# Two butterfly networks that take their layer norm in groups of four tiles

**Trace summary.** The page is one execution under the profiler, slowest core; times in us unless marked ns, Lnnn a source line. Parts: engine busy times, 40 slices in busy tenths (PEclk is TensorE's granted clock), DMA queues, the critical chain, the costliest instruction groups (busy, mean ns, idle before and its releaser), DMA issues. The chain is left out here.

```text
span 3491.4 us, 63399 instructions
## 1 busy us (share of the span) xinstructions
PE 2807.7 (80%) x22143; PEld 2023.7 (58%) x22143; DVE 2639.5 (76%) x4925; ACT 1692.3 (48%) x1742; POOL 1736.8 (50%) x1061
## 2 busy tenths in 40 slices
PE   4399999779889499999758977687877778766599
PEld 4399999656666399999637941232322323222498
DVE  7478778667777478778676667799998999888565
ACT  1033332223222133332232249999998999997132
POOL 4433333323332233333361049898997989995100
PEclk9999999879899699999858989999998999998799
DMA  5355555310110355555431000032130230313200
GB/s 206 129 180 171 183 178 169 124 31 29 40 37 22 103 178 171 183 177 168 132 92 36 0 31 1 13 67 61 26 73 18 63 67 19 73 39 74 65 25 25
DMA packets 241201, 303.79 MB, mean 87 GB/s; under 512 B 99012, under 2 KB 203752, under 8 KB 234984
## 3 DMA queue, kind: packets, MB, share of 16 engines
q1 hardware_dynamic: 214972, 246.06, 23.8%
q0 software_dynamic: 19456, 53.77, 4.6%
q10 hardware_dynamic: 6576, 1.37, 0.2%
HBM read 224.57 MB, written 72.37 MB: 85 GB/s over the span
## 5 line engine op out<-in xcount | busy, mean ns | idle before, releaser
L2207 ACT ACTIVATE window_pair<-window_pair,tables_offset 128x2048 f32<-128x2048 f32 x512 | 985.2, 1998 | 21.1 <-DVE window_pair L2317 16.1
L2119 PE MATMUL window_pW<-window_pair,tables_reduce 128*32 128x512 f32 x4096 | 556.8, 627 | 173.7 <-ACT window_pair L2207 140.3
L2317 DVE TENSOR_TENSOR window_pair<-window_feat,window_pB 128x1008 f32<-128x1008 f32 x512 | 607.1, 1194 | 53.6 <-PE window_pW L2119 52.7
L73 POOL TENSOR_TENSOR moe_experts_w2l<-moe_experts_w2s,moe_experts_w2h 128x2048 fp32r<-128x2048 f32 x64 | 294.5, 4602 | 581.4 <-DVE moe_experts_w2h L68 581.4
L2255 POOL TENSOR_TENSOR window_pair<-window_feat 128x1040 f32<-128x1040 f32 x256 | 512.6, 2023 | 77.6 <-PE window_pW L2119 77.4
L2255 POOL TENSOR_TENSOR window_pair<-window_feat_off,window_feat 128x1040 f32<-128x1040 f32 x256 | 515.5, 2034 | 39.1 <-PE window_pW L2119 25.9
L692 ACT ACTIVATE moe_experts_h<-moe_experts_pH,moe_experts_b1T 128x308 f32<-128x308 f32 x512 | 255.7, 518 | 422.1 <-PE moe_experts_pH L82 387.9
L68 DVE CAST moe_experts_hTh<-moe_experts_h 128x256 fp32r<-128x256 f32 x512 | 222.7, 435 | 195.3 <-ACT moe_experts_h L692 195.2
L80 PE MATMUL moe_experts_pH<-moe_experts_xTh,moe_experts_w1h 128*128 128x308 f32 x1024 | 318.9, 311 | 15.3 <-DVE moe_experts_xTl L73 15.3
L2119 PEld LDWEIGHTS window_pW<-window_pair,tables_reduce 128*32 128x32 f32 x4096 | 90.1, 110 | 388.8 <-ACT window_pair L2207 237.5
L81 PE MATMUL moe_experts_pH<-moe_experts_xTl,moe_experts_w1h 128*128 128x308 f32 x1024 | 311.8, 304 | 0.0
(11 more groups left out here) (346 smaller groups left out, 6081.4 us busy)
## 6 DMA issues: line engine op xcount, KB each, us to landing
moe_experts_w1s<-in_L_ffn_w_dram SPq DMA_DIRECT2D x64, 1024.0 KB, 5.0
moe_experts_w2s<-in_L_ffn_w_dram SPq DMA_DIRECT2D x64, 1024.0 KB, 5.4
window_wide<-window_band SPq DMA_DIRECT2D x64, 512.0 KB, 6.2
moe_experts_xr<-xe SPq DMA_DIRECT2D x64, 256.0 KB
ye<-moe_experts_yo POOLq DMA_DIRECT2D x64, 256.0 KB, 4.2
window_band<-window_prob SPq DMA_DIRECT2D x32, 512.0 KB, 4.4
xe<-moe_route_zeros SPq DMA_DIRECT2D x9, 1024.0 KB, 16.2
moe_experts_b2s<-in_L_ffn_b_dram SPq DMA_DIRECT2D x64, 128.0 KB, 3.8
```

What stands on the lines that cost most here:

```text
L73: return eng.tensor_tensor(low, whole, high.bitcast(F32), ALU.subtract)
L2119: last = nc.tensor.matmul(pW[q * FT:(q + 1) * FT, b, :], wt["reduce"][:, k].rearrange("p two h k -> p (two h k)"), pair[st % RING][:, q, : ...
L2207: nc.scalar.activation(pair[st % RING][:], pair[st % RING][:], ACT.Gelu, bias=wt["offset"][:, st:st + 1]).then_inc(s["gelu_ready"], 1)
L2317: nc.vector.tensor_tensor(pair[st % RING][:, :, 0:DVE_TOKENS].rearrange("p (b q) t -> p b q t", q=HALF), feat[p][:, :, st + 1:st + 1 + DVE ...
```

**Starting point.**

| what | value |
|---|---|
| median of three runs | 3487.4 us |
| the profiled execution: its time, its span | 3493.01 us, 3491.4 us |
| TensorE, VectorE, ScalarE, GpSimd busy | 2807.7, 2639.5, 1692.3, 1736.8 us |
| second network, first cut of h (VectorE) begins | 3303.92 us |
| reload of b_down, from issue to landing | 6.1 us |
| power over 4 columns on GpSimd, in the linear attention (L292), median of 8 | 1.045 us |

**Task.**

```python
def _layernorm(x, axis=-1, eps=1e-05):
    m = jnp.mean(x, axis=axis, keepdims=True)
    v = jnp.var(x, axis=axis, keepdims=True)
    return (x - m) / jnp.sqrt(v + eps)
...
        h = jnp.einsum('bsd,dh->bsh', x, W_exp) + b_exp
        h = butterfly(h, up_weights, D_HIDDEN)
        h = jax.nn.gelu(h + up_bias, approximate=False)
        h = butterfly(h, down_weights, D_HIDDEN)
        y = jnp.einsum('bsh,hd->bsd', h, W_con) + b_con
        return y + down_bias
...
    x = x + 0.5 * _L1_ffn_ref(_layernorm(x, axis=-1), ...)
    x = x + _L1_attn_ref(_layernorm(x, axis=-1), ...)
    x = x + 0.5 * _L1_ffn_ref(_layernorm(x, axis=-1), ...)
```

**Modification.** The stages of their own are gone. Each network makes a group norm: VectorE takes the moments of group g + 2 in group g, behind the cuts of h, and GpSimd the power of four columns. In the second network VectorE also takes the statistics of these four tiles there, and the reload of the weights is issued at the network's start; VectorE waits for all of it behind its first normalisation, ScalarE for b_up. VectorE's loop over pairs of groups is written out.

```diff
-def layer_norm_stats(nc, tag, x_res, stats, mean, rstd, neg_half, NT, taken, moves=(), x_in=None):
...
-def butterfly_ffn(nc, tag, T, x_res, mean, rstd, cst, folded, stats, moves=(), out=None,
-                  prefetch=None):
+def butterfly_ffn(nc, tag, T, x_res, mean, rstd, cst, folded, stats, later_stats, moves=(), out=None,
+                  prefetch=None, loads=None):
...
+        norm = GroupNorm(nc, ph, "norm", NT, stats, mean, rstd, cst["neg_half"])
+        stats_done = ph.sem("stats_done")
+        loaded = {n: ph.sem("loaded_" + n) for n in (loads or ())}
...
+            for n, sem in loaded.items():
+                sp.dma_start(folded[n][:], loads[n]).then_inc(sem, 16)
             for to, source in moves:
                 sp.dma_start(to, source).then_inc(moved, 16)
...
+            def moments(g):
+                if loads is not None:
+                    for j in range(GT):
+                        token_stats(nc, stats, x_res, GT * g + j).then_inc(stats_done, 1)
+                    dve.wait_ge(stats_done, GT * (g + 1))
+                norm.moments_of(dve, g)
+
             def normalise(g, p):
                 dve.wait_ge(xT_in_psum, after(g - 2))
+                dve.wait_ge(norm.rstd_ready, g + 1)
...
                     cut_low(nc.vector, hTl[p][:, f, :], h[:, f % NR, :], hTh[p][:, f, :]).then_inc(h_split, 1)
+                if g + 2 < G:
+                    moments(g + 2)
                 for j in range(GT):
...
+            moments(0)
             normalise(0, 0)
+            for n in loaded:
+                dve.wait_ge(loaded[n], 16)
             cut_high(nc.vector, w_up_h[:], w_up[:]).then_inc(w_cut, 1)
             dve.wait_ge(w_cut, 1)
             cut_low(nc.vector, w_up_l[:], w_up[:], w_up_h[:]).then_inc(w_cut, 1)
             split_x(0, 0)
             cut_high(nc.vector, w_down_h[:], w_down[:]).then_inc(w_cut, 1)
-            with dve.Fori(0, G // 2 - 1) as i:
-                for p in range(2):
-                    group(i, p)
-            group(G // 2 - 1, 0)
-            group(G // 2 - 1, 1, last_of_all=True)
+            moments(1)
+            for g in range(G):
+                group(g // 2, g % 2, last_of_all=(g == G - 1))
...
                 for raw in prefetch["cleared"]:
                     nc.gpsimd.memset(raw, 0.0).then_inc(cleared, 1)
+            norm.power(pool, 0)
             pool.wait_ge(w_cut, 3)
             cut_low(nc.gpsimd, w_down_l[:], w_down[:], w_down_h[:]).then_inc(w_cut, 1)
+            for g in range(1, G):
+                norm.power(pool, g)
...
+            if "b_up" in loaded:
+                act.wait_ge(loaded["b_up"], 16)
...
-                    layer_norm("ffn0_ln")
-                    butterfly_ffn(nc, "ffn0", T, x_res, mean, rstd, cst, folded, stats,
+                    butterfly_ffn(nc, "ffn0", T, x_res, mean, rstd, cst, folded, stats, stats,
                                   [(stored[n], folded[n][:]) for n in shapes], prefetch=raw)
...
-            layer_norm("ffn1_ln", taken=False, moves=[(folded[n][:], stored[n]) for n in shapes])
-            butterfly_ffn(nc, "ffn1", T, x_res, mean, rstd, cst, folded, None, out=out)
+            butterfly_ffn(nc, "ffn1", T, x_res, mean, rstd, cst, folded, stats, None, out=out, loads=stored)
```

More of the change, by code:

```diff
@@ L1175, in group @@
                                             ALU.add).then_inc(biased, 1)
-                    if stats is not None and j:
+                    if later_stats is not None and j:
                         dve.wait_ge(biased, after(t - 1))
-                        token_stats(nc, stats, x_res, t - 1)
-                if stats is not None:
+                        token_stats(nc, later_stats, x_res, t - 1)
+                if later_stats is not None:
                     dve.wait_ge(biased, after(GT * g + GT - 1))
-                    token_stats(nc, stats, x_res, GT * g + GT - 1)
+                    token_stats(nc, later_stats, x_res, GT * g + GT - 1)
+            moments(0)
             normalise(0, 0)
+            for n in loaded:
+                dve.wait_ge(loaded[n], 16)
             cut_high(nc.vector, w_up_h[:], w_up[:]).then_inc(w_cut, 1)
@@ L2428, in macaron_kernel @@
         cst = make_constants(nc, ph, NT, E, C, H, BD)
-        def layer_norm(tag, taken=True, moves=(), x_in=None):
-            layer_norm_stats(nc, tag, x_res, stats, mean, rstd, cst["neg_half"], NT, taken, moves, x_in)
         def experts(tag):
```

**After the run.** New time over old: 0.996, so close to no change.

| what | before | after |
|---|---|---|
| median of seven runs | 3486.97 us | 3474.81 us |
| lowest to highest | 3484.45 to 3493.09 us | 3471.46 to 3476.16 us |
| ratio after to before, 95% interval | | 0.996 (0.9949 to 0.9972) |
| span of the profiled execution | 3491.4 us | 3469.9 us |

On 3487 us the interval means 10 to 18 us saved. The two profiled executions lie 21.5 us apart, more than the runs as a whole: the one of before was among its slowest, the one of after was its fastest. So the spans are not subtracted here; positions inside a network are compared.

The account below looks back on a forecast made before the run. The prediction took each network's serial start before TensorE as the bound where the change acts: 11.6 us saved in the second, 5.7 in the first, less 1.4 given back, 15.9 off 3487.4, so 3471.5 us (range 3467 to 3477.5).

Parts of the forecast that it names:

- The second network's start, up to the cut of w_up: Second network, first statistics to cut of w_up: four columns' norm replaces 32, then the reload of b_down decides; 11.6 us saved.
- The first network's start: First network, norm start to first normalisation: GpSimd's three clears, then the short power, about 2.6 us for 8.2; 5.7 saved.
- The give-back: First group of each network: second normalisation waits for a power behind GpSimd's cut of w_down; 0.7 us each, 1.4 in all.
- its own terms, 1.05 and 1.38 us: Second group's power and normalisation behind the cut of w_down, delaying VectorE's first cut of h by about 2.0 us.
- No cost in later groups: Later groups: statistics and moments run while VectorE waits for the first down product and should cost TensorE nothing.
- The rival by which 14 groups would cost 33 us: Later groups: 2.4 us of statistics and moments each don't fit beside TensorE; 33 us against 17 saved, 3504 us; slower 0.02.

**Why the prediction was right, and where its terms were off.**

The forecast was 3471.5 us, 15.9 us less, by two shorter starts and a small give-back; measured were 3474.81 us, with 10 to 18 us saved. **The main cause of the measured outcome is the serial start of the two networks: up to the cut of w_up it fell from 20.05 to 7.61 us in the second, and up to the first normalisation from 8.23 to 2.26 us in the first.** Before, all 32 tiles had to be normed, and in the second network also counted into statistics, before the first weight could be cut. Afterwards four tiles are enough, and the rest goes where VectorE waited for TensorE. By the rows, the second network's 12.4 us are 9.1 of statistics, 4.4 of GpSimd's power, 1.5 at the end of the stage of its own (from the power's end to the normalisation 1.57 us before and 0.11 after) and 0.2 of small operations, less 2.8 of waiting for the reload; the first network's 6.0 are 4.4 of the power, 1.5 at the end of its stage and 0.1 of small operations. So a quarter of the first network's gain is not the smaller norm but the stage's end. With the change in the second network alone the kernel took 3475.76 us (ratio 0.9964), with the change in the first alone 3481.99 (0.9986), and before 3486.35; the two gains, 12.6 and 4.9 us by these ratios of 3487 us, add up to the whole within their intervals. Writing VectorE's loop out, without any norm changed, gave 3486.97 us (0.9999).

Point by point:

- **The second network's start, up to the cut of w_up, forecast 11.6 us less, was 12.4 less.** The step itself (statistics and power fall off the path, and the reload ends the wait) was right. Its size was off because the forecast took the time at which the reload of b_down, the last of the four, is issued from the old trace, 2.3 us behind the stage's first statistics; there, b_up's issue ahead of it took 1.72 us. In the changed kernel b_up's issue took 0.43, so b_down was issued 0.9 us behind the first statistics, and landed at 3269.45 (6.58 us later, where the forecast had 6.1). With each weight waited for only ahead of its own cut, the cut of w_up came another 2.81 us earlier behind the first statistics and so did the network's end: that is what the reload still cost.
- **The first network's start, forecast 5.7 us, was about 6 at the normalisation**, 2.26 us instead of 8.23 from the first norm operation. The forecast had 2.6 us there (8.2 less 2.6 is 5.6, and it wrote 5.7), as it added GpSimd's three memsets to the power; they ran beside VectorE's first moments and were over at 1833.45 us, before the power's input was there, and the power started at 1833.81. About 0.5 us of the gain is lost ahead of that: the first norm operation comes 4.83 us behind the last VectorE instruction of the stage before, the fold of b_down, and 4.30 in the kernel before. All kernels here that norm inside the first network show 4.83 to 4.88, all that keep the stage 4.30 to 4.33. What in the network's beginning takes it is open. A further 0.47 us come from the normalisation itself (1.38 us for 1.85), and 0.6 are given back in the first group. The network as a whole gained 5.3 us, 5.0 were forecast.
- **The give-back (the second group's normalisation waits for a power that stands behind GpSimd's cut of w_down), forecast 0.7 us in each network, was sized too small: 1.1 us in the second network and 0.6 in the first in the two profiled executions, 1.7 and 1.4 where the clock didn't hide a part.** From the cut of w_up to the last addition it is 193.82 us, 192.71 before, and in the first network 193.50 and 192.91. The forecast let the second group's power start when GpSimd's cut of w_down ends, and put VectorE's first cut of h 2.0 us later (its own terms, 1.05 and 1.38 us behind the cut's end, give 1.7); it came 2.4 us later in the second network and 2.1 in the first, counted from the cut of w_up. It left out that the moments which the power needs are themselves held by this cut: one addition of 128x4 took 3.32 us where the same line has a median of 0.164. So the power started 0.80 us behind the cut's end in the second network and 0.44 in the first. With the power moved ahead of the cut the stretch fell to 192.03 us (a single execution), so the delay was worth 1.8. The two profiled executions show less because TensorE's clock rose late in that of before, 4.4 and 4.8 us behind a network's first up product. Where only VectorE's loop was written out, it rose 3.1 us behind in both, and the old networks took 192.08 us and, for the first, 192.05. A step between up products takes 0.43 us at the lower level of the clock and 0.23 at the higher, so the 1.3 us of difference in the second network cost some 0.6 (an estimate from these steps).
- **No cost in later groups** was right: the steps between groups are 23.30 us in both on average up to the last, and TensorE waits for nobody in them. The rival by which 14 groups would cost 33 us fails there. VectorE did lose its 2 us of idle time ahead of the first addition, but the second down product runs meanwhile.

That the sum came so near is in part luck: the start of the second network was forecast 0.8 us too small, and the give-back was too small as well, so that the two errors offset each other in part.

The sum over both networks by the traces is 5.3 + 11.4 = 16.7 us, near the upper end of the timed interval; the medians say 12.2. Beside the trace in which only the loop was written out, where TensorE's clock rose earlier in both networks, the old networks took 206.35 and 216.36 us for 207.21 and 217.29, and the gains are 4.5 and 10.4 us, 14.9 in all. The spread of single runs, 5 to 9 us in either kernel, doesn't allow more. Part of this spread has a place: in the attention between the networks the step from the 9th to the 13th of its 32 additions to x_res took 146.4 us in three of seven traces and 143.2 to 143.4 in the other four, either value both with the first network's norm changed and with it unchanged. The two profiled executions differ by 3.2 us in it, a part of the 21.5 us between their spans. What makes this step longer is open.

**What to carry to other kernels.**

A stage that prepares everything for the next one costs its full length when the next one could begin with an eighth of it: look for the first consumer, and do for it alone what it needs. The rest belongs into the wait of an engine that is not the bottleneck, where 2.3 us a group of the second network were free here. Then look at what newly ends the start (here a reload waited for as a whole, 2.8 us) and at small operations queued behind a long one on another engine (here 1.8 us).

**What the hardware showed that was not expected.**

GpSimd's 4.6 us cut holds some of VectorE's instructions and lets others pass. The line of the first moment over all 16 groups and both networks of the kernel after, and that of the mean (minimum, median and maximum in ns):

```profile
L234 DVE TENSOR_TENSOR ffn_norm_msum<-all_stats x16: 157/164/3317, 1832.7 to 3408.5; 128x4 f32<-128x4 f32 x16
L238 DVE TENSOR_SCALAR all_mean<-ffn_norm_msum x16: 169/170/4427, 1833.1 to 3408.9; 128x4 f32<-128x4 f32 x16
```

In the second network the four statistics, which read one tile each, ran at their usual 1.40 us while the cut ran, and the addition of two columns of SBUF behind them was held for 3.32 us. In the first network the three additions had begun before the cut did at 1842.17, and the next instruction, the mean, a scaling of one input, was held for 4.43 us, until the cut was over at 1846.74. At that network's start the last of GpSimd's memsets, which only writes, ran from 1832.51 to 1833.45: the additions beside it took their usual 0.16 us, and the mean 0.42 for 0.17, until the memset was over:

```profile
1833.06 0.42 DVE L238 TENSOR_SCALAR all_mean<-ffn_norm_msum 128x4 f32<-128x4 f32 x1
```

The Trainium skill, in "SBUF — State Buffer", section "Who interferes with whom", says that VectorE and GpSimd share a pair of SBUF ports under an exclusive lock, and that a VectorE instruction with two SBUF inputs contends with a GpSimd instruction that reads SBUF, not with one that only writes it. By the same section of the Trainium skill a VectorE instruction in a two-port mode, which tensor_scalar can enter, contends with GpSimd as well, while one with at most one SBUF input outside these modes doesn't. The cases above (1.40, 3.32 and 4.43 us beside the cut, 0.16 and 0.42 beside the memset) agree with it, down to a result of four columns.

TensorE's granted clock at the second network's start rose at quite different times for the same work: the step between up products fell from 0.43 us (the lower of its two levels) to 0.23 us (the higher) 3.1 to 5.2 us behind the first up product. A rise at 5.2 us (the kernel after) and one at 3.1 us (the kernel that takes the second group's power ahead of GpSimd's cut) came behind the same idle time of 5.5 us, so the pause before it doesn't explain it. In the kernel before, a later rise did cost time: the old second network took 192.71, 192.21 and 192.08 us from the cut of w_up to the last addition with rises 4.4, 3.5 and 3.1 us behind. In the kernel after it cost nothing that shows: with the rise at 5.2 us the stretch from the cut of w_up to the last addition was 193.82 us, with a rise at 3.5 us, in the kernel that changes only the second network, 193.86, as VectorE's cuts of h ended the first group's start in both.
